# First half of x transposed in blocks by VectorE instead of TensorE, in a kernel of attention and routed experts

**Profiler page.** One profiled execution on the slowest core, in us unless ns is written; L12 is line 12 of the kernel. 1 busy time (PEld: TensorE's weight loads), 2 busy tenths in 40 slices (PEclk: granted clock), 3 DMA queues, 4 the chain that ended last, 5 costly groups with the idle time before them and its releaser, 6 DMA issues.

```text
span 1046.7 us, 15551 instructions
## 1 busy us (share of the span) xinstructions
PE 1023.7 (98%) x5276; PEld 870.9 (83%) x5276; DVE 731.3 (70%) x933; ACT 549.7 (53%) x964; POOL 519.2 (50%) x422
## 2 busy tenths in 40 slices
PE   7999999999999999999999999999999999999997
PEld 6777888887888887888887887799999999999996
DVE  3696577368576468576458577777888877888873
ACT  3335465336455336455336455466666556666553
POOL 0062456364366374365384577624555544555544
PEclk9999999999999999999999999999999999999999
DMA  6710012501143401143301134699999999999983
GB/s 196 273 56 1 21 61 101 171 21 54 58 182 111 161 28 53 61 172 118 124 24 58 61 126 156 214 273 245 253 237 269 261 248 273 255 245 255 267 226 40
DMA packets 160377, 157.27 MB, mean 150 GB/s; under 512 B 73784, under 2 KB 123448, under 8 KB 158280
## 3 DMA queue, kind: packets, MB, share of 16 engines
q1 hardware_dynamic: 149928, 129.33, 41.0%
q0 software_dynamic: 10400, 27.31, 10.3%
HBM read 115.42 MB, written 41.21 MB: 150 GB/s over the span
## 4 chain that ended last, share of the span: by engine, by line
PE 76%; DVE 8%; issue 3%; DMA 1%; ACT 1%; POOL 0%; SPq 0%; POOLq 0%; DVEq 0%; ACTq 0%
PE ps L1238 25%; PE ps L1240 25%; PE ps L1239 25%; DVE xr_part L865 1%; PE ps L1279 1%; DVE pT_lo L706 1%; DVE ps L843 1%; DVE xr_part L863 1%; DVE prob_t L908 1%; DVE neg_max L903 1%; DVE xrT_lo L706 1%; DVE ps L880 1%; DMA xrow<-xk_slots 0%; DVE x L825 0%; DMA xk_slots<-xk,row_idx 0%
## 5 line engine op out<-in xcount | busy, mean ns | idle before, releaser
L706 DVE TENSOR_TENSOR wu_lo<-w_raw,wu_hi 128x1024 fp32r<-128x1024 f32 x128 | 188.7, 1503 | 26.9 <-ACT wu_hi L521 26.3
L1199 POOL TENSOR_TENSOR h_lo<-hsq,h_hi 128x512 fp32r<-128x512 f32 x64 | 98.3, 1537 | 173.7 <-DVE hsq L1016 173.7
L557 ACT ACTIVATE ps<-prob_t 32x256 f32<-32x256 f32 x368 | 139.3, 379 | 24.0 <-DVE prob_t L908 19.5
L1238 PE MATMUL ps<-xe_hi,wu_hi 128*128 128x256 f32 x512 | 145.7, 285 | 2.3 <-DVE xe_lo L964 2.3
L1239 PE MATMUL ps<-xe_lo,wu_hi 128*128 128x256 f32 x512 | 145.7, 285 | 0.0
L1240 PE MATMUL ps<-xe_hi,wu_lo 128*128 128x256 f32 x512 | 145.6, 284 | 0.0
L521 ACT ACTIVATE wu_hi<-w_raw 128x1024 fp32r<-128x1024 f32 x128 | 129.8, 1048 | 0.0
L591 ACT ACTIVATE prob<-ps,neg_max 128x1024 f32<-128x1024 f32 x32 | 35.7, 1116 | 137.4 <-DVE neg_max L903 137.4
L1238 PE MATMUL ps<-v_hi,pT_hi 128*128 128x512 f32 x256 | 102.1, 399 | 1.7 <-DVE pT_lo L706 1.5
L661 ACT ACTIVATE relu<-ps 128x512 f32<-128x512 f32 x64 | 38.3, 599 | 123.8 <-PE ps L1240 123.8
L1238 PEld LDWEIGHTS ps<-xe_hi,wu_hi 128*128 128x128 f32 x512 | 99.0, 193 | 3.3 <-issue 2.7
(11 more groups left out here) (188 smaller groups left out, 2353.8 us busy)
## 6 DMA issues: line engine op xcount, KB each, us to landing
w_raw<-in_L_cond_w_key SPq DMA_DIRECT2D x64, 512.0 KB, 7.6
w_raw<-in_L_cond_w_value SPq DMA_DIRECT2D x64, 512.0 KB, 5.9
g_row<-gate_slots SPq DMA_DIRECT2D x16, 514.0 KB, 5.7
x_in<-in_x SPq DMA_DIRECT2D x8, 1024.0 KB, 5.2
x<-in_x SPq DMA_DIRECT2D x4, 2048.0 KB, 9.0
out<-x SPq DMA_DIRECT2D x4, 2048.0 KB, 9.6
xrow<-xk_slots SPq DMA_DIRECT2D x64, 128.0 KB, 6.0
gate_rows<-xr SPq DMA_DIRECT2D x25, 256.0 KB, 2.0
```

The source lines that it names most:

```text
L557: op = nc.scalar.activation(out, in_, ACT.Copy)
L706: tt(out, in_, hi_part.bitcast(F32), ALU.subtract).then_inc(done, 1)
L1199: tt(h_lo[:, 2 * g:2 * g + 2, :].rearrange("p f n -> p (f n)"), hsq[:, g % 2, :], h_hi[:, 2 * g:2 * g + 2, :].rearrange("p f n -> p (f n)" ...
L1238: nc.tensor.matmul(out, l_hi, r_hi, start=start, stop=False)
```

**Timings so far.**

| | before |
|---|---|
| median of 3 runs | 1046.91 us (1046.88 to 1047.12) |
| profiled execution | 1048.52 us, span 1046.7 us |
| TensorE matmul busy | 1023.7 us (98%) |
| VectorE busy | 731.3 us (70%) |
| ScalarE busy | 549.7 us (53%) |
| GpSimd busy | 519.2 us (50%) |
| mean granted TensorE clock | 0.995 |

**Task.**

```python
Q2 = X2 @ Wq2 + bq2;  K2 = X2 @ Wk2 + bk2;  V = X @ Wv + bv      # X = [X1e, X2]
A = softmax(Q2 @ K2.T * s) - alpha * softmax(Q1 @ K1.T * s)
x = x + A @ V
xprev = shift rows of x by one, first row from the state
xk = x + (xprev - x) * time_maa_k;  xr = x + (xprev - x) * time_maa_r
slot = expert of the token (hash) and its place among that expert's rows
h = square(relu(expert_in @ w_key));  y = (h @ w_value)[slot]
x = x + sigmoid(xr @ w_recept.T) * y
```

**Change tried.** In batches 1 to 3 the first half of x is no longer loaded as it lies and transposed by 16 TensorE transposes. SyncE loads it in blocks of 32x32, with 16 DMAs a batch whose contiguous pieces are 32 elements, placed so that four VectorE block transposes of 128x512 give the same result in the same PSUM banks; ScalarE and VectorE split them as before. These loads are issued among the gate rows of the batch before. Besides, in the last tile of batches 0 to 2 TensorE multiplies the gate product behind the values of the tile before, ScalarE copies the gate product out after splitting the probabilities, VectorE adds that tile's values after its low parts, and the shifted rows of that place are made after the next batch's x. In the last tile of every batch ScalarE moves 8 of the 16 pieces of probabilities and VectorE 8; before it was 12 and 4.

```diff
--- before.py
+++ after.py
@@ -210,6 +210,7 @@
         def gate_bank(n):
             return ps[:, 1 if n >= L and (L - n) % 2 else 5, :]
 
+        ld_xb = sem("ld_xb")
         ld_wqk = [sem(f"ld_wqk{i}") for i in range(2 * DC)]
         ld_x, ld_wv2, ld_wv1 = (sem(n) for n in ("ld_x", "ld_wv2", "ld_wv1"))
         ld_tok, ld_small, ld_brow, ld_wr = (sem(n) for n in ("ld_tok", "ld_small", "ld_brow", "ld_wr"))
@@ -341,7 +342,7 @@
 
 
         def act_moves(i):
-            return ACT_MOVES if i else 8
+            return ACT_MOVES if 0 < i < J - 1 else 8
 
         def block_move(m):
             a, c = m % 4, m // 4
@@ -394,6 +395,14 @@
                 sp.wait_ge(tr_done, after + 1)
                 sp.dma_start(x_in_flat, x_v[b][:, h * JH * D:(h + 1) * JH * D]).then_inc(ld_x, 16)
 
+            def load_blocks(b, s):
+
+                h = half(0)
+                rows = A["x"][b].rearrange("(s k j) (c a i) -> s a k (j c) i", s=4, k=32, a=4, i=32)[s]
+                for a in range(4):
+                    sp.dma_start(x_in_flat[32 * a:32 * a + 32, s * D:(s + 1) * D].rearrange("k (q i) -> k q i", i=32),
+                                 rows[a][:, h * JH * DC:(h + 1) * JH * DC, :]).then_inc(ld_xb, 16)
+
             def load_residual(b):
                 sp.dma_start(x1_of(b), x_v[b]).then_inc(ld_x1[b % 2], 16)
 
@@ -425,7 +434,6 @@
             sp.dma_start(wr_raw[:], A["w_recept"].rearrange("(c p) d -> p c d", p=P)).then_inc(ld_wr, 16)
             sp.wait_ge(crow_ok, 1)
             sp.dma_start(crow_dram, crow4[:]).then_inc(crow_stored, 16)
-            load_half(1, 0, TR(0, 7))
             sp.wait_ge(u_ok, 1)
             load_residual(0)
             sp.wait_ge(crow_stored, 16)
@@ -433,6 +441,9 @@
             sp.wait_ge(wv_lo_ok, 1)
             sp.wait_ge(out_done, OUT0)
             load_residual(1)
+            sp.wait_ge(tr_done, TR(0, 7) + 1)
+            for k in range(4):
+                load_blocks(1, k)
 
             def load_unit(e, u):
                 if u < KU:
@@ -459,17 +470,18 @@
                 gate_row(n)
             for b in range(1, B):
                 made = J * b - ROW_AHEAD
-                store_gate_row(made - 1)
                 load_half(b, 1, TR(b, 3))
-                load_gate_row(made - 1)
-                if b < B - 1:
-                    load_half(b + 1, 0, TR(b, 7))
+                gate_row(made - 1)
                 wait_x1(sp, b - 1, LATE - 1)
                 wait_x1(sp, b - 1, J - 1)
                 store_base(b - 1)
                 load_row(b)
                 for n in range(made, J * b):
                     gate_row(n)
+                    if b < B - 1 and n > made:
+                        if n == made + 1:
+                            sp.wait_ge(tr_done, TR(b, 7) + 1)
+                        load_blocks(b + 1, n - made - 1)
                 if b < B - 1:
 
                     sp.wait_ge(xk_step, 3 * J * b)
@@ -592,7 +604,8 @@
                                          accum_out=row_sum[:, i:i + 1]).then_inc(exp_done, 1)
                     if s == NT - 1:
                         gate_split(L)
-                    if s >= LAG:
+                    ends = i == J - 1 and b < B - 1
+                    if s >= LAG and not ends:
                         gate_out(s - LAG)
                     if s:
                         act.wait_ge(p_lo, 2 * s)
@@ -615,6 +628,8 @@
                     act.wait_ge(p_dve, s + 1)
                     for g in range(2):
                         p_hi_part(g)
+                    if ends:
+                        gate_out(s - LAG)
                     if b == 0 and i in WR_AT:
                         wr_split(2 * WR_AT.index(i))
                         wr_split(2 * WR_AT.index(i) + 1)
@@ -712,12 +727,34 @@
             dve.wait_ge(misc_done, 1)
             nc.vector.tensor_copy(condT[:].rearrange("p c b -> p (c b)"), misc_ps[:, 0:DC * B]).then_inc(misc_ok, 1)
 
+            def x_lo(b, p, c):
+                h = half(p)
+                dve.wait_ge(tr_hi, TR(b, DC * p + c) + 1)
+                lo(xT_lo[:, c, h * SH:(h + 1) * SH], tr_bank(TR0 + DC * p + c),
+                   xT_hi[:, c, h * SH:(h + 1) * SH], tr_lo)
+
             def x_split(b, p):
-                h = half(p)
                 for c in range(DC):
-                    dve.wait_ge(tr_hi, TR(b, DC * p + c) + 1)
-                    lo(xT_lo[:, c, h * SH:(h + 1) * SH], tr_bank(TR0 + DC * p + c),
-                       xT_hi[:, c, h * SH:(h + 1) * SH], tr_lo)
+                    x_lo(b, p, c)
+
+            def x_block_transposes(b, c):
+
+                if c == 0:
+                    dve.wait_ge(ld_xb, 16 * 16 * b)
+                    dve.wait_ge(exp_done, b * J)
+                elif c == 2:
+                    dve.wait_ge(g_out, J * b - LAG)
+                    dve.wait_ge(g_t_lo, J * b - LAG)
+                nc.vector.transpose(tr_bank(TR0 + c).rearrange("p (t s k) -> p t s k", t=JH, s=4),
+                                    x_in[:].rearrange("p s (t c i) -> p t s c i", t=JH, c=DC)[:, :, :, c, :]
+                                    ).then_inc(tr_done, 1)
+
+            def x_block_split(b):
+                for c in range(DC):
+                    x_block_transposes(b, c)
+                    if c:
+                        x_lo(b, 0, c - 1)
+                x_lo(b, 0, DC - 1)
 
             def m_split(k):
                 dve.wait_ge(out_hi, k + 1)
@@ -886,8 +923,9 @@
 
             def batch(b):
                 if b:
-                    x_split(b, 0)
+                    x_block_split(b)
                     pv_evacuate(b - 1, J - 1)
+                    shifted_rows(J * b + 1 - LAG)
                 z_split(b, 0, 0)
                 if b == 0:
                     dve.wait_ge(wv_hi_ok, 1)
@@ -924,16 +962,19 @@
                         tt(b_row[:], row_ps, b_row[:], ALU.add).then_inc(row_ok, 1)
                     if s == NT - 1:
                         gate_split(L)
-                    if i and s + 2 >= LAG and s < NT - 2:
+                    ends = i == J - 1 and b < B - 1
+                    if i and s + 2 >= LAG and s < NT - 2 and not ends:
                         shifted_rows(s + 2 - LAG)
                     elif s == NT - 1:
                         shifted_rows(L + 3)
                     if s + 1 >= LAG and i < J - 1:
                         gate_transpose(s + 1 - LAG)
-                    if i:
+                    if i and not ends:
                         pv_evacuate(b, i - 1)
                     for g in range(2):
                         p_lo_part(b, i, g)
+                    if ends:
+                        pv_evacuate(b, i - 1)
                     if b == 0 and i in WR_AT:
                         wr_split(2 * WR_AT.index(i))
                         wr_split(2 * WR_AT.index(i) + 1)
@@ -1263,13 +1304,8 @@
                         op.then_inc(out_done, 1)
 
             def transpose_x(b, p, first):
-                pe.wait_ge(ld_x, 16 * (2 * b + p + 1))
+                pe.wait_ge(ld_x, 16 * (b + 1 + (b > 0 or p)))
                 for c in range(DC):
-                    if c == 0 and p == 0 and not first:
-                        pe.wait_ge(exp_done, b * J)
-                        pe.wait_ge(g_out, J * b - LAG)
-                        pe.wait_ge(g_t_lo, J * b - LAG)
-
                     if first and c == 0:
                         pe.wait_ge(misc_ok, 1)
                     elif b == 0 and p == 1 and c == 0:
@@ -1394,7 +1430,6 @@
 
             def batch(b):
                 if b:
-                    transpose_x(b, 0, False)
                     values(b - 1, J - 1)
                 z_tiles(b, 0)
                 if b == 0:
@@ -1404,7 +1439,8 @@
                     scores(b, i)
                     if n == L - 1:
                         transpose_xr(L)
-                    if n >= 0:
+                    ends = i == J - 1 and b < B - 1
+                    if n >= 0 and not ends:
                         gate_product(n)
                     if i == 0:
                         if b == 0:
@@ -1414,6 +1450,8 @@
                         mean_row(b)
                     if i:
                         values(b, i - 1)
+                    if ends:
+                        gate_product(n)
                     if b == 0 and i in WR_AT:
                         wr_transposes(2 * WR_AT.index(i))
                         wr_transposes(2 * WR_AT.index(i) + 1)
```

**Estimate beforehand.** TensorE was taken to bound the kernel where the change acts, between batches. 1046.9 plus 2.1 at the boundaries plus 1.1 in the last tile gave 1050.1 us; predicted was 1049.8, between 1046.8 and 1052.0.

**Outcome.** The kernel now needs 0.54% more time.

The changed kernel takes 1052.08 us (median of 5 runs, 1050.11 to 1055.47) against 1046.91 us (5 runs with two added later, 1045.55 to 1051.92): the medians lie 5.2 us apart. The ratio worked out from all these runs is 1.0054 with a 95% interval from 1.0028 to 1.0079, that is 5.7 us more, between 2.9 and 8.3. The profiled execution took 1054.44 us, with a span of 1052.7 us and a granted clock of 0.995, as before.

A forecast was written before the change was run, and what follows sets the result against it.

The forecast's parts named there:

- this chain and this wait: Batch boundaries: the second half's load starts only behind VectorE's fourth transpose, 492.9 instead of 489.0, holding TensorE's second transposes.
- The size of the loss at a boundary: Each of three boundaries: second transposes start at 498.1, not 497.4, losing 0.7 us each, 2.1 in all.
- the load's 5.2 us: Batch boundaries: the second half of x takes 5.2 us to land, from 492.9 to 498.1.
- The loss in the last tile: Last tile of the fourth batch: four more VectorE copies put 1.77 us ahead of the low part, counted as 1.1.

**Why the prediction was wrong in size.**

The forecast was slower by 2.9 us, to 1049.8 us and at most 1052.0; its terms add up to 3.2 us, 2.1 at the batch ends and 1.1 in the last tile, and it gave no reason for the 0.3 us between. Measured was 1052.08 us, by the ratio slower by 5.7 us (2.9 to 8.3): 3.9 us in the batches and 1.8 us behind them.

**The main cause is the load of the second half of x, which starts only when VectorE has transposed the first.** The two halves share one buffer. Before, TensorE read the first half out of it in 1.91 us. VectorE comes to it only after its copies, its low parts and the addition of a tile's values, and takes four block transposes with two splits between them. So the load goes out 14.0 us after the start of VectorE's maximum over the scores of the batch's last tile instead of 10.0 (10.4 at the first batch end), and TensorE stops for it 1.15, 1.31 and 1.02 us at the three batch ends. With TensorE's second transposes put behind the second instead of the first z tile, 12 matmuls later, these stops are gone and the time from the eighth to the 32nd tile's maximum is 4.4 us less, 476.8 us against 481.2 (477.3 before the change). The forecast named this chain and this wait, and that step held.

**The size of the loss at a boundary was the first step that failed.** It was put at 0.7 us, the delay of the load's issue with the load's 5.2 us behind it; measured were 1.18, 1.48 and 1.18. At the third boundary the chain on VectorE was right to 0.13 us (the fourth transpose ended 13.98 us after the maximum, 13.85 by the forecast's rows). The term that was too small is the load: put at the 5.2 us that the profile page of the kernel before lists, it took 5.55, 5.72 and 5.42 us from its issue to TensorE's next transpose, 0.2 to 0.5 us more. At the third boundary the second transposes start 1.09 us later than before, counted from the maximum, and the group itself takes 1.97 us instead of 1.91. In all, the boundaries lost 3.8 us where 2.1 were forecast.

**The loss in the last tile did not come.** This was the second step that failed: the forecast gave 1.1 us to VectorE's four additional copies ahead of the low part for which TensorE waits in the last tile of the fourth batch. TensorE's stop there is 1.19 us after and 1.15 before, and it resumes 12.7 us after the maximum in both. VectorE's timeline of the kernel before shows where the copies went.

```profile
641.94 1.76 DVE L843 COPY ps<-prob_t 32x256 f32<-32x256 f32 x4
...
644.34 2.52 DVE L863 TENSOR_TENSOR xr_part<-x 128x512 f32<-128x512 f32 x1
```

And of the kernel after.

```profile
646.12 3.52 DVE L880 COPY ps<-prob_t 32x256 f32<-32x256 f32 x8
...
650.28 0.79 DVE L900 TENSOR_TENSOR xr_part<-x 128x512 f32<-128x512 f32 x1
```

The subtraction of two tensors in SBUF took 2.52 us where it ran beside a whole GpSimd multiplication (645.01 to 646.30) and 0.79 us where it began shortly before the end of the same one (649.21 to 650.51). In both kernels it ended 0.56 us after that operation of GpSimd, so the 1.76 us of copies filled time that VectorE lost anyway. With the old order of the last tile and four copies put back, the subtraction took 2.56 us again, and TensorE resumed at the same 12.7 us. The Trainium skill, "SBUF — State Buffer", section "SBUF: two separate sides", says that a VectorE operation with two inputs in SBUF and a GpSimd operation that reads SBUF exclude each other from a shared pair of ports for the length of an instruction; the trace agrees: this subtraction takes 0.69 us in most places and 2.52 here.

**A loss of 1.8 us behind the batches was not forecast at all.** This was the third step that failed: the sum had no term for it. The last scatter of rows and the load of the experts' first rows take 4.87 and 4.93 us instead of 3.81 and 4.18. Six kernels in which VectorE transposes x show it and two in which TensorE does don't, among them the kernel before with as many DMAs as the changed one (36.2 us from the 32nd maximum to the first transpose of the experts' rows, 38.4 with the change). The changed kernel with one DMA of whole rows a batch still shows it (38.3 us). So neither the number of DMAs nor the small packets cause it. The likely cause was not tried: in all six kernels, and in neither of the two, a 16 KB load of instructions meets these scatters, which then land about 1 us later. Why the load of the rows is longer too stays open. Together, 3.9 us in the batches and 1.8 us here are the measured 5.7.

**What the saved transposes could have brought.** With VectorE's transposes cut from 128x512 to 128x32, each boundary ended 0.6 to 0.7 us earlier than in the kernel before, not the 1.9 us of the transposes: TensorE then meets the stop of 0.72 us for the probabilities, which the transposes had covered (1.1 us at the first batch end), and still 0.3 us for the load. So two thirds of the gain are not there even then, mostly since TensorE's transposes had filled a wait. The new order of the last tile was no cost: with the block transposes and the old order of the last tile the kernel took 1057.19 us.

The Trainium skill, "VectorE: DVE Perf Modes", section "The three transpose paths", gives a 128x128 transpose in bf16 as 390 ns on TensorE and 311 ns on VectorE, the latter in blocks of 32x32 only. For fp32 in this kernel, counted over a group whose operations overlap, the trace has the reverse order: 16 on TensorE in 1.91 us are 0.12 us each, and the 128x512 of one VectorE instruction take 0.71 us, 0.18 us for each 128x128.

**What to carry to other kernels.**

Work that is moved off the bounding engine must be followed to what it releases: here a buffer that the next load waits for, so that its release 4 us later became a stop of over 1 us on TensorE. Before counting removed work as a gain, see what the bounding engine would wait for if the work were not there. If a load has become the last to arrive, putting its consumer behind other ready work is the cheap repair: here putting the second transposes one z tile, 12 matmuls, later took 4.4 us back.

**What was not expected of the hardware.**

A VectorE operation beside GpSimd can cost more than three times its own time (2.52 against 0.69 us), so four additional copies ahead of it, 1.76 us, moved TensorE's next start by only 0.03 us. A transpose of 128x32 takes 0.2 us where 128x512 takes 0.71: a sixteenth of the data kept over a quarter of the time. And the way from the last tile to the experts' first rows took 1.5 to 2.2 us longer in every kernel in which VectorE transposes x, some 170 us after the last of these transposes. The part in the scatters goes with a 16 KB load of instructions that falls among them only in these kernels; that it causes the delay was not tried.
